# Second attention: both turns of probabilities side by side, then weighing, keys and values, with three banks changing hands

## The diff under test

On PE each stretch had the order scores, turn, keys, weighing, turn, values; it now has scores, turn, turn, weighing, keys, values, with the extra work behind as before. The fixed banks are given up: the turns use bank 2 for even sets, which they share with the values, and bank 1 or bank 0 for odd ones; keys alternate between banks 0 and 1; queries use bank 0 and normalised rows bank 1. The waits are rewritten to fit. ScalarE now takes all four exponentials of a stretch before it copies the high part of the next keys (between them before), and VectorE makes the low part after both reciprocals and, in stretch 0, after normalising the rows. The number of instructions of each kind stays the same. Lines where only a bank has another name are left out of the diff.

```diff
@@ -1204,7 +1204,9 @@
         x_ready = core.sem("a1_x_ready")
         parked = core.sem("a1_parked")
 
-        GB, VB, PT, NUM, SCORES = bank[0], bank[1], bank[2], bank[3], (bank[4:6], bank[6:8])
+        QUERIES, ROWS, VALUES, NUM, SCORES = bank[0], bank[1], bank[2], bank[3], (bank[4:6], bank[6:8])
+        KEYS = (bank[0], bank[1])
+        TURNED = (bank[2], bank[1], bank[2], bank[0])
         Y = NUM[:, 0:P]
         BY_ACT = (3, 6, 7)
...
@@ -1340,22 +1342,22 @@
                     if n is not None:
                         keep_max(n, d)
                     m, s = (late, 6) if d == 0 else (n, 2 * d - 2)
-                    if m is not None and s not in BY_ACT:
-                        keep_probs(m, s)
+                    if m is not None:
+                        for u in (s, s + 1):
+                            if u not in BY_ACT:
+                                keep_probs(m, u)
+                    if n is not None:
+                        invert(n, 2 * d)
+                    if d == 2 and t is not None:
+                        low_rows(t, q)
+                    if d == 0 and t is not None:
+                        normal_rows(t, q)
+                    if n is not None:
+                        invert(n, 2 * d + 1)
                     if d < 3 and n is not None:
                         low_keys(n, d + 1)
                     if d == 3 and t is not None:
                         low_keys(t, 0)
-                    if n is not None:
-                        invert(n, 2 * d)
-                    if m is not None and s + 1 not in BY_ACT:
-                        keep_probs(m, s + 1)
-                    if d == 0 and t is not None:
-                        normal_rows(t, q)
-                    if d == 2 and t is not None:
-                        low_rows(t, q)
-                    if n is not None:
-                        invert(n, 2 * d + 1)
                     if d == 2 and late is not None:
                         statistics(late)
...
@@ -1428,24 +1430,23 @@
                     if d and n is not None:
                         keep_values(n, d - 1)
                     m, s = (late, 6) if d == 0 else (n, 2 * d - 2)
-                    if m is not None and s in BY_ACT:
-                        keep_probs(m, s)
+                    if m is not None:
+                        for u in (s, s + 1):
+                            if u in BY_ACT:
+                                keep_probs(m, u)
                     if d == 2 and t is not None:
                         high_rows(t, q)
+                    if n is not None:
+                        exponential(n, 2 * d)
+                        exponential(n, 2 * d + 1)
                     if d < 3 and n is not None:
                         high_keys(n, d + 1)
                     if d == 3 and t is not None:
                         high_keys(t, 0)
-                    if n is not None:
-                        exponential(n, 2 * d)
                     if d == 1 and late is not None:
                         keep_outputs(late, 1)
                     if d == 3 and n is not None:
                         keep_outputs(n, 0)
-                    if n is not None:
-                        exponential(n, 2 * d + 1)
-                    if m is not None and s + 1 in BY_ACT:
-                        keep_probs(m, s + 1)
             high_rows(0, 0)
             high_queries(0, 0)
             high_keys(0, 0)
@@ -1471,13 +1472,15 @@
             def turn_probs(m, s):
 
                 pe.wait_ge(scaled, 8 * m + s + 1)
-                if s:
-                    kept(pe, m, s - 1)
+                if s % 2 == 0:
+                    wait(pe, v_kept, 4 * m + s // 2 + 1)
                 else:
-                    kept(pe, m - 1, 7)
+                    made = 4 * m + (s + 1) // 2 + 1
+                    wait(pe, k_lo_ready, min(made, 4 * NB) if isinstance(m, int) else made)
+                bank_of = TURNED[s % 4]
                 for k, (at, rows) in enumerate(BLOCKS):
                     for i in range(2):
-                        mm = pe.transpose(PT[0:rows, (2 * k + i) * P:(2 * k + i + 1) * P], probs[:, s % 4, i, at:at + rows], T["ident"][:, :])
+                        mm = pe.transpose(bank_of[0:rows, (2 * k + i) * P:(2 * k + i + 1) * P], probs[:, s % 4, i, at:at + rows], T["ident"][:, :])
                 mm.then_inc(probs_turned, 1)
 
             def weigh(m, s):
@@ -1502,37 +1505,49 @@
                 half, k = divmod(j, 2)
                 at, rows = BLOCKS[k]
                 wait(pe, v_kept, 4 * n + j)
+                if j:
+                    kept(pe, n, 2 * j - 2)
+                else:
+                    kept(pe, n - 1, 6)
                 w = slice(512 * half, 512 * half + 512)
-                three_products(pe, VB[0:rows, :], (kv_hi[:, p, at:at + rows], kv_lo[:, p, at:at + rows]),
+                three_products(pe, VALUES[0:rows, :], (kv_hi[:, p, at:at + rows], kv_lo[:, p, at:at + rows]),
                                (T["wv"][0][:, w], T["wv"][1][:, w]), True, True).then_inc(v_done, 1)
 
             def queries(n, c, p):
                 if c == 0:
                     pe.wait_ge(kv_ready, 2 * n + 2)
-                wait(pe, k_lo_ready, 4 * n + 2 * c)
+                    kept(pe, n - 1, 3)
+                else:
+                    pe.wait_ge(k_lo_ready, 4 * n + 1)
+                    kept(pe, n - 1, 7)
                 for i in range(4):
-                    mm = pe.matmul(GB[:, i * P:(i + 1) * P], T["wq"][:, 4 * c + i, :], kv[:, p, 0:P], start=True, stop=True)
+                    mm = pe.matmul(QUERIES[:, i * P:(i + 1) * P], T["wq"][:, 4 * c + i, :], kv[:, p, 0:P], start=True, stop=True)
                 mm.then_inc(q_done, 1)
 
             def keys(n, d, p):
                 if d == 0:
                     pe.wait_ge(kv_lo_ready, n + 1)
-                if d % 2:
-                    pe.wait_ge(k_lo_ready, 4 * n + d)
+                    pe.wait_ge(q_lo_ready, 2 * n + 1)
+                elif d == 1:
+                    kept(pe, n - 1, 5)
+                elif d == 2:
+                    pe.wait_ge(q_lo_ready, 2 * n + 2)
                 else:
-                    pe.wait_ge(q_lo_ready, 2 * n + d // 2 + 1)
+                    kept(pe, n, 1)
+                    following = 2 * n + 4
+                    pe.wait_ge(kv_ready, min(following, 2 * NB) if isinstance(n, int) else following)
                 for i in range(2):
                     c = 2 * d + i
-                    mm = three_products(pe, two(GB)[:, i, 0:W], (T["wk"][0][:, c, :], T["wk"][1][:, c, :]),
+                    mm = three_products(pe, two(KEYS[d % 2])[:, i, 0:W], (T["wk"][0][:, c, :], T["wk"][1][:, c, :]),
                                         (kv_hi[:, p, :], kv_lo[:, p, :]), True, True)
                 mm.then_inc(k_done, 1)
 
             def turn_rows(t):
                 pe.wait_ge(xn_ready, t + 1)
                 pe.wait_ge(cn_ready, t + 1)
-                wait(pe, k_lo_ready, 4 * t - 1)
-                pe.transpose(GB[:, 0:P], xn[:, :], T["ident"][:, :])
-                pe.transpose(GB[:, P:J], cn[:, :], T["ident"][0:S, 0:S]).then_inc(turned, 1)
+                kept(pe, t - 1, 1)
+                pe.transpose(ROWS[:, 0:P], xn[:, :], T["ident"][:, :])
+                pe.transpose(ROWS[:, P:J], cn[:, :], T["ident"][0:S, 0:S]).then_inc(turned, 1)
 
             def project(b):
                 pe.wait_ge(oT_ready, 2 * b + 2)
@@ -1548,18 +1563,15 @@
                     m, s = (late, 6) if d == 0 else (n, 2 * d - 2)
                     if m is not None:
                         turn_probs(m, s)
-                    if d == 2 and t is not None:
-                        pe.wait_ge(kv_ready, 2 * t + 2)
+                        turn_probs(m, s + 1)
+                    if d < 2 and late is not None:
+                        weigh(late, 4 + 2 * d)
+                    if d >= 2 and n is not None:
+                        weigh(n, 2 * d - 4)
                     if d < 3 and n is not None:
                         keys(n, d + 1, p)
                     if d == 3 and t is not None:
                         keys(t, 0, q)
-                    if d < 2 and late is not None:
-                        weigh(late, 4 + 2 * d)
-                    if d >= 2 and n is not None:
-                        weigh(n, 2 * d - 4)
-                    if m is not None:
-                        turn_probs(m, s + 1)
                     if n is not None:
                         values(n, d, p)
                     if d == 0 and n is not None:
```

More of the change, by code:

```diff
@@ L1280, in keep_probs @@
                 wait(dve, av_done, 8 * m + s - 3)
-                nc.vector.tensor_copy(turnedP[:, s % 4, :, :, :], PT[:, :].rearrange("p (k h t) -> p k h t", k=2, h=2)).then_inc(kept_by_dve, 1)
+                nc.vector.tensor_copy(turnedP[:, s % 4, :, :, :], TURNED[s % 4][:, :].rearrange("p (k h t) -> p k h t", k=2, h=2)).then_inc(kept_by_dve, 1)
             def normal_rows(t, p):
```

(14 more changed lines are left out.)

## The computation

```python
x = layer_norm(x, ln_m_g, ln_m_b)            # context, 64 x 77 x 128
lat = layer_norm(latents, ln_l_g, ln_l_b)    # the running x, 64 x 128 x 128
q = lat @ Wq
kv_input = concatenate([x, lat], axis=1)     # 205 rows for each batch
k, v = split(kv_input @ Wkv, 2, axis=-1)     # 16 heads of 64
attn = softmax(einsum('bhid,bhjd->bhij', q, k) * 64 ** -0.5)
out = einsum('bhij,bhjd->bhid', attn, v)     # heads joined: 1024
return out @ Wout                            # added to the running x
```

## Baseline

| | |
|---|---|
| device time, median of 3 (range) | 2507.07 us (2505.0 to 2507.42) |
| the profiled execution: time, span | 2506.4 us, 2504.5 us |
| PE, VectorE, ScalarE, GpSimd busy in the span | 91%, 73%, 60%, 31% |
| mean granted TensorE clock | 0.96 of full |
| stretches of one batch in the trace, from the first score product to that of the next stretch | d=3 4.80 us (1502.34 to 1507.14), d=0 5.29 us (to 1512.43), d=1 6.64 us (to 1519.07), d=2 5.30 us (to 1524.37) |
| copy of one set of turned probabilities by VectorE (L1281), copy of values by ScalarE (L1400), one exponential (L1378) | mean 685 ns, 592 ns, 442 ns |
| normalising of the next rows on VectorE in stretch 0 (L1286 and L1289, in the trace) | 1.18 us (1511.05 to 1512.23) |
| output projection on PE in stretch 1 (L1540, in the trace) | 1.92 us (1517.15 to the next scores at 1519.07) |

### One profiled run, no edit

One profiled execution on the slowest core, in us unless ns is written; L12 is line 12 of the kernel. 1 busy time (PEld: TensorE's weight loads), 2 busy tenths in 40 slices (PEclk: granted clock), 3 DMA queues, 4 the chain that ended last, 5 costly groups with the idle time before them and its releaser, 6 DMA issues. The chain is left out here.

```text
span 2504.5 us, 66589 instructions
## 1 busy us (share of the span) xinstructions
PE 2279.4 (91%) x21157; PEld 1886.6 (75%) x21157; DVE 1829.1 (73%) x4439; ACT 1496.0 (60%) x4301; POOL 773.2 (31%) x877
## 2 busy tenths in 40 slices
PE   2999998899979999999999999999999999798807
PEld 1777776788867888888888888888888888575407
DVE  6888887588856767666767767766767766477896
ACT  2666666433325666666666666666666666546965
POOL 2777775000002333333333333333333333340000
PEclk9999999599998999999999999999999999899958
DMA  3110000000000000000000000000000000000004
GB/s 90 45 40 12 14 14 3 1 1 0 0 3 4 6 4 5 5 5 4 5 4 5 5 5 5 4 5 4 5 5 5 4 5 4 4 0 1 0 0 135
DMA packets 54341, 29.26 MB, mean 12 GB/s; under 512 B 12385, under 2 KB 51938, under 8 KB 54290
## 3 DMA queue, kind: packets, MB, share of 16 engines
q1 hardware_dynamic: 54000, 28.55, 4.1%
q10 hardware_dynamic: 290, 0.07, 0.0%
HBM read 20.21 MB, written 8.39 MB: 11 GB/s over the span
## 5 line engine op out<-in xcount | busy, mean ns | idle before, releaser
L1252 POOL TENSOR_TENSOR a_probs<-a_probs,a_rden 128x410 f32<-128x410 f32 x512 | 451.7, 887 | 968.0 <-DVE a_rden L1275 968.0
L1378 ACT ACTIVATE a_probs<-bank,a_negmax 128x205 f32<-128x205 f32 x1024 | 435.0, 442 | 1.2 <-DVE a_negmax L1269 1.2
L1480 PE MATMUL bank<-ident,a_probs 128*128 128x128 f32 (+1 forms) x2048 | 336.3, 287 | 1.2 <-DVE a_turned_probs L1281 1.0
L1411 ACT CAST a_k_hi<-bank 128x412 fp32r<-128x412 f32 x256 | 128.6, 502 | 330.7 <-PE bank L50 326.4
L1269 DVE TENSOR_REDUCE a_negmax<-bank 128x2 f32<-128x410 f32 x512 | 274.3, 577 | 48.3 <-PE bank L1467 48.3
L1496 PE MATMUL bank<-a_turned_probs,a_v 128*64 128x128 f32 (+1 forms) x4096 | 281.6, 278 | 0.9 <-ACT a_turned_probs L1386 0.8
L1480 PEld LDWEIGHTS bank<-ident,a_probs 128*128 128x128 f32 (+1 forms) x2048 | 218.7, 144 | 72.6 <-issue 44.9
L1496 PEld LDWEIGHTS bank<-a_turned_probs,a_v 128*64 128x64 f32 (+1 forms) x4096 | 219.9, 136 | 28.0 <-ACT a_turned_probs L1386 1.0
L1281 DVE COPY a_turned_probs<-bank 128x512 f32<-128x512 f32 x320 | 219.2, 685 | 7.0 <-PE bank L1480 0.2
L1378 ACT ACTIVATION_READ_ACCUMULATOR a_probs<-bank,a_negmax 128x1 f32 x1024 | 220.1, 215 | 0.0
L1316 DVE TENSOR_TENSOR a_k_lo<-bank,a_k_hi 128x412 fp32r<-128x412 f32 x256 | 150.2, 587 | 70.7 <-ACT a_k_hi L1411 49.0
(11 more groups left out here) (305 smaller groups left out, 5749.9 us busy)
## 6 DMA issues: line engine op xcount, KB each, us to landing
a_ctx<-in_ctx SPq DMA_DIRECT2D x128, 38.5 KB
x_parked<-x SPq DMA_DIRECT2D x64, 64.0 KB, 1.6
x<-x_parked SPq DMA_DIRECT2D x16, 256.0 KB, 2.9
out_x<-x SPq DMA_DIRECT2D x16, 256.0 KB, 2.4
a_mask<-in_mask SPq DMA_DIRECT2D x16, 154.0 KB, 2.5
gate_up_raw<-in_gate_up SPq DMA_DIRECT2D x1, 768.0 KB, 5.0
wq_by_dim<-in_wq SPq DMA_DIRECT2D x1, 512.0 KB, 5.1
wk_by_dim<-in_wk SPq DMA_DIRECT2D x1, 512.0 KB, 4.1
```

The lines of the kernel that those rows point to most:

```text
L1252: nc.gpsimd.tensor_tensor(probs[:, s % 4, :, :], probs[:, s % 4, :, :], rden[:, 2 * s:2 * s + 2].unsqueeze(2).to_broadcast([P, 2, J]), ALU ...
L1378: x = nc.scalar.activation(probs[:, s % 4, e, :], two(SCORES[s // 2 % 2][e])[:, s % 2, 0:J], ACT.Exp, bias=negmax[:, s, e:e + 1], accum_ou ...
L1480: mm = pe.transpose(PT[0:rows, (2 * k + i) * P:(2 * k + i + 1) * P], probs[:, s % 4, i, at:at + rows], T["ident"][:, :])
```

## On the chip

The kernel now needs 4.7% more time.

The changed kernel takes 2623.38 us (median, 2621.63 to 2625.15), the kernel before 2506.12 us in the runs beside it. The ratio is 1.0468, 95% interval 1.045 to 1.0486: 117 us slower. The profiled execution took 2622.87 us, its span is 2621.0 us.

What follows compares the result with a forecast made beforehand. PE, busy for 198.83 of 200 us, was taken to bound the second attention before the change, then to wait in every stretch. Terms of 0.8 + 0.4 + 0.45 + 0.7 = 2.35 us a batch gave 150 us, taken as 138: 2645 us, range 2555 to 2710.

Steps and rivals of the forecast that it cites:

- a new chain that PE waits for: Second attention, every stretch: next scores wait for exponentials, then the keys' high and low parts; 2.35 us a batch.
- A chain from scores to scores of 5.2 us at least: Each stretch: scores to maxima 1.05 us, maxima 1.08, four exponentials of 0.43, high part 0.50, gap 0.13, low part 0.59, hand-over 0.1.
- the normalising of rows on VectorE: Stretch 0: 1.18 us of normalising between the reciprocals, ahead of the low part; stretch about 5.7 against 5.29 us.
- Stretch 1 at 7.35 us: Stretch 1: first turn waits for the values' copy, projection for a copy of outputs; about 7.35 against 6.64 us.
- the row that the prediction named: Profile row of the values' copy, ending at 1503.59 in a stretch like stretch 1; the first turn must wait for it.
- The keys no longer wait for the low part of the queries: On PE: the change saves the keys' short wait for the queries' low part; no separate size was given.
- The sum of new waits: All four stretches: 0.8 + 0.4 + 0.45 + 0.7 = 2.35 us for each batch, 150 us for 64.
- Fewer switches between kinds of products on PE: On PE: the new order saves a few switches between kinds of products, about 0.1 us each by estimate.
- The 12 us taken off for saved switches: Whole kernel: saved switches may pay back some of the 150 us, so 138 us was taken as likeliest.
- The other side: Keys' conversion hides behind values and queries, PE keeps about 0.4 us saved; about 2475 us; chance of faster by over 0.2% 0.08.

## Review

### Why the prediction was right

The main cause of the 117 us is that the change puts the conversion of the next keys (high part on ScalarE, low part on VectorE) at the end of every stretch, behind two things at once: all four exponentials, and keys that PE makes only after both turns and the weighing. PE, busy for 198.83 of 200 us before, then stands idle until the low part is done (0.77 us in stretch 3) and is busy for 185.36. With two exponentials left out and the keys made ahead of the weighing, the time fell from 2623 to 2532 us and the batch from 23.92 to 22.47 us; before the change it took 22.04.

From PE's rows, averaged over the batches between 1300 and 1600 us and read from start to start, the 1.88 us of a batch are made up so: scores later through the keys' low part 1.18 us (0.23, 0.20 and 0.75 in stretches 0, 2 and 3), the first turn later through the values' copy 0.60 (stretches 1 and 3), rows and projection later through the outputs' copy 0.50 (stretch 1), and PE's own work longer by 0.20; saved is 0.59, the wait of the keys for the low part of the queries in stretches 1 and 3. These come to 1.89.

- **PE bounded the stage before, so a new chain that PE waits for would lengthen the stretch.** Right. 1.88 us a batch times 64 is 120 us, against 117 measured.
- **A chain from scores to scores of 5.2 us at least, set by the exponentials ahead of the conversion.** Right in size, half right in cause. The stretches came to 5.58 (5.7 predicted), 5.56 (5.75) and 5.60 us (5.6). But the prediction named only the exponentials. With two of the four left out the kernel still took 2623.73 us, and stretch 3 got longer, 5.80 us, because its keys were made too late, behind a turn that waited longer for the values' copy. With the keys early and all exponentials kept it took 2601.16 us. In stretches 0 and 2 the exponentials are the longer of the two paths (early keys changed neither, half the exponentials took 0.2 us from each); in stretch 3 the two end within 0.11 us of each other. That the 5.6 came out so well is partly luck: the maxima of stretch 3 started 1.30 us behind the scores, where 1.45 were counted, and from their end to the high part it took 1.88 us, where four exponentials were counted with 1.72. In stretch 0 the normalising of rows on VectorE adds to the chain, as forecast: the low part starts 0.27 us after the high part is done, in stretch 2 after 0.03.
- **Stretch 1 at 7.35 us, through the values' copy and the projection's wait for the outputs.** Right: 7.18 us. In the timeline the first turn was idle for 0.21 us (the row that the prediction named gives 0.4) and the projection for 0.29 us. The values' copy costs as much in stretch 3, 0.28 us, where it delays the keys. The prediction had that wait in stretch 1 alone and left it out of the sum for 3.
- **The keys no longer wait for the low part of the queries.** Right, and worth more than "short": 0.21 us in stretch 1 and 0.38 in stretch 3, 0.59 us a batch or 38 us in all. The sum of new waits had no term for it.
- **Fewer switches between kinds of products on PE, about 0.1 us each saved.** Wrong, and this is the step that failed, though it was small: PE's own work got longer, by 0.20 us a batch. In stretches 0 and 2 two turns, keys, weighing and values took 3.46 us from the first turn's start to the queries and now take 3.52; with half of the exponentials left out, where nothing makes PE wait in stretch 2, that stretch takes 5.35 us against 5.30 before. The weighing costs PE more next to turns than next to keys, as the last section shows.
- **The total.** 2645 us was forecast, 22 us too many. The four stretches were summed to 2.35 us a batch and measured at 1.88: stretches 0, 1 and 2 came 0.12 to 0.19 us shorter than forecast, and stretch 3 as forecast. The 12 us taken off for saved switches were not saved by them.
- **The other side, conversion hidden behind values and queries, about 2475 us.** It didn't come near. The saved wait was there, but the conversion wasn't hidden. Even with both holds gone the kernel took 2532 us: the first turns came 1.02 us a batch later, waiting for the values' copy out of the bank that they now share, against 0.59 us saved at the keys. With the order as it was and only the new banks, it took 2654 us.

What isn't settled is how much of the changed kernel's time the shared banks cost. The first turn is 0.60 us a batch later through them, but the exponentials would probably still hold stretch 3 without that, as they did with the keys early (5.46 us). Nor are the 91 us that came back the price of the order alone: with two exponentials left out of each stretch, ScalarE also has 0.82 us less to do ahead of its copies. All eight banks are in use, and the new order with separate banks wasn't tried.

### What to carry to other kernels

When a producer's conversion (PE to ScalarE to VectorE) feeds the next step of PE, its place in each engine's program order decides the step's length: before moving it behind other work, add up the whole loop from PE back to PE and compare it with PE's own time per step. Two paths that end together look like one in a trace: taking away either alone gave 22 us or none, both together 91, so test them together as well. A time that stays the same doesn't say that nothing moved: with half of the exponentials gone PE's waits shifted from one copy to another. And banks and order have to be changed as one, because a bank that two users share makes the second wait for a copy wherever that copy stands in its engine's queue.

### What the runs showed of the hardware

A gap between PE's weight loads goes with the weighing, whose weights are 128x64 pieces. The timeline of the weight loads before the change:

```profile
1508.93 0.19 PEld L50 LDWEIGHTS bank<-a_kv_hi,wk_lo 128*128 128x128 f32 x1
1509.22 0.86 PEld L1496 LDWEIGHTS bank<-a_turned_probs,a_v 128*64 128x64 f32 x16
1510.25 0.43 PEld L1480 LDWEIGHTS bank<-ident,a_probs 128*128 128x128 f32 x4 [0.17 <-issue]
```

And after it, where turns come ahead of the weighing and keys behind it:

```profile
1511.97 0.86 PEld L1483 LDWEIGHTS bank<-ident,a_probs 128*128 128x128 f32 x8
1512.99 0.86 PEld L1499 LDWEIGHTS bank<-a_turned_probs,a_v 128*64 128x64 f32 x16 [0.16 <-issue]
1514.02 0.19 PEld L48 LDWEIGHTS bank<-a_kv_hi,wk_hi 128*128 128x128 f32 x1 [0.17 <-issue]
```

Before, the gap in front of the weighing was 0.10 us (1509.12 to 1509.22) and the one behind it 0.17; now they are 0.16 and 0.17. Eight transposes took 1.03 us from their start to that of the weighing (1511.97 to 1513.00), and 0.84 us to the start of the keys when these came next, in the kernel with only the keys moved ahead of the weighing (1501.08 to 1501.92). Turns next to the weighing therefore cost about 0.2 us. A part of it comes back where keys stand next to values: from their start to the next product the keys take 0.76 us, where they took 0.83 ahead of the weighing, and the values 0.71 instead of 0.78 behind a turn. What is left is 0.06 us in stretches 0 and 2, where a saving of 0.1 for each switch was expected. The Trainium skill ("TensorEngine Tiling (Array Packing)", Key Properties) says that changing the tiling mode drains TensorE. The gaps on both sides of the 128x64 pieces agree with it.

The second surprise was how steeply waits add up along engines that work in program order. With only the conversion moved ahead of the exponentials, and the keys still late, PE waited up to 1.9 us for the projection's input and up to 1.0 us for the values' copy, and the batch went from 23.92 to 28.94 us, with a mean granted clock of 0.92 between 1500 and 1700 us where the changed kernel has 1.00.
